# Warm-up matmuls on four signed values from VectorE instead of zeros from GpSimd

**Profiler page.** How to read it: one execution, slowest core, us unless ns; L and a number is a source line. 1 busy time by engine, 2 the same in 40 slices (tenths; PEclk the granted TensorE clock), 3 DMA queues, 4 the chain that set the end, 5 groups by cost and what they waited for, 6 DMA issues and landing times.

```text
span 121.2 us, 1784 instructions; the slowest of 8 cores (120.0 to 121.2 us)
## 1 busy us (share of the span) xinstructions
PE 114.5 (94%) x678; PEld 89.0 (73%) x678; DVE 50.0 (41%) x136; ACT 55.7 (46%) x112; POOL 33.2 (27%) x71
## 2 busy tenths in 40 slices
PE   6999999999999999999999999999999999999730
PEld 6978888888889888888888988888758468374100
DVE  0548930000001950000005995884067095197851
ACT  4232663754100586316111024794129848477670
POOL 1000075758000095004400030000024036063970
PEclk9999888888888888888888888888888888888886
DMA  4899999998600000000000000000000004004035
GB/s 101 192 291 326 311 318 307 279 293 201 264 0 5 0 0 0 0 0 3 5 0 0 5 3 0 0 0 0 0 0 0 5 0 151 24 0 173 0 135 211
DMA packets 5960, 10.92 MB, mean 90 GB/s; under 512 B 576, under 2 KB 704, under 8 KB 5952
## 3 DMA queue, kind: packets, MB, share of 16 engines
q1 hardware_dynamic: 5808, 10.55, 29.0%
q10 hardware_dynamic: 144, 0.26, 0.6%
HBM read 8.72 MB, written 2.10 MB: 89 GB/s over the span
## 4 chain that ended last, share of the span: by engine, by line
PE 91%; POOL 4%; DVE 1%; issue 1%; POOLq 1%
PE ring L316 7%; PE gram L294 7%; PE ring L276 7%; PE ring L278 7%; PE ring L277 7%; PE ring L318 7%; PE ring L317 7%; PE ring L385 4%; PE ring L325 4%; PE ring L258 4%; PE ring L260 3%; PE ring L259 3%; PE gram L277 3%; PE ring L377 3%; PE gram L276 3%; PE ring L378 3%
## 5 line engine op out<-in xcount | busy, mean ns | idle before, releaser
L316 PE MATMUL ring<-lang_hi,hT_hi 128*128 128x512 f32 x32 | 14.2, 444 | 0.0
L317 PE MATMUL ring<-lang_lo,hT_hi 128*128 128x512 f32 x32 | 13.9, 433 | 0.0
L318 PE MATMUL ring<-lang_hi,hT_lo 128*128 128x512 f32 x32 | 13.9, 433 | 0.0
L436 ACT ACTIVATE zT<-ring 128x512 f32<-128x512 f32 x12 | 6.7, 599 | 11.8 <-PE ring L278 9.4
L635 DVE TENSOR_TENSOR lang_lo<-ring,lang_hi 128x512 fp32r<-128x512 f32 x4 | 2.7, 682 | 21.8 <-ACT lang_hi L436 21.8
L780 DVE BATCH_NORM_STATS2 st<-ring 128x6 f32<-128x512 f32 x8 | 5.5, 690 | 13.0 <-PE ring L325 13.0
L660 DVE TENSOR_TENSOR D<-gram,small_in 128x256 f32<-128x256 f32 x4 | 1.6, 419 | 22.0 <-PE gram L294 22.0
L940 POOL TENSOR_TENSOR neg_m<-zero_eps,mv 128x1 f32<-128x1 f32 x11 | 2.6, 237 | 27.4 <-DVE mv L788 27.4
L316 PEld LDWEIGHTS ring<-lang_hi,hT_hi 128*128 128x128 f32 x32 | 7.0, 218 | 4.3 <-issue 2.0
L456 ACT ACTIVATE scale_cols<-scale_turned 32x128 f32<-32x128 f32 x16 | 4.9, 306 | 9.8 <-DVE scale_turned L669 9.5
L294 PEld LDWEIGHTS gram<-zT 128*64 128x64 f32 x256 | 8.7, 155 | 0.8 <-issue 0.8
(11 more groups left out here) (106 smaller groups left out, 261.0 us busy)
## 6 DMA issues: line engine op xcount, KB each, us to landing
stage<-xT SPq DMA_DIRECT2D x8, 256.0 KB, 8.1
stage<-x SPq DMA_DIRECT2D x2, 1024.0 KB, 10.0
out<-stage SPq DMA_DIRECT2D x7, 256.0 KB, 2.1
stage<-w_langT SPq DMA_DIRECT2D x4, 256.0 KB, 6.5
stage<-w_gravT SPq DMA_DIRECT2D x4, 256.0 KB, 7.8
stage<-w_v SPq DMA_DIRECT2D x4, 256.0 KB, 6.6
stage<-w_oT SPq DMA_DIRECT2D x4, 256.0 KB, 7.0
bias_b<-bias SPq DMA_DIRECT2D x1, 256.0 KB, 12.4
```

Of the source, the lines that this page charges most:

```text
L316: pe.matmul(fill_bank(n), hT_hi[b][:, c, sl], M_hi[:, c, :], start=c == 0, stop=False)
L317: pe.matmul(fill_bank(n), hT_hi[b][:, c, sl], M_lo[:, c, :], start=False, stop=False)
L318: last = pe.matmul(fill_bank(n), hT_lo[b][:, c, sl], M_hi[:, c, :], start=False, stop=c == DC - 1)
L436: act.activation(dst, fill_bank(n), ACT.Copy).then_inc(taken, 1)
```

**Timings so far.**

| What | Value |
|---|---|
| Profiled execution, its own time | 123.0 us |
| Its span on the slowest core (core 1) | 121.2 us |
| Spans of the 8 cores | 120.0 to 121.2 us |
| Granted TensorE clock, mean of each core | 0.821 to 0.826 |
| TensorE matmuls busy | 114.5 us (94%) |
| VectorE, ScalarE, GpSimd busy | 50.0, 55.7, 33.2 us |
| Chain that ended last | PE 91%, POOL 4%, DVE 1% |
| Warm-up matmuls on that chain (L385) | 4% |

**Reference program.**

```python
def reference(x, adj, W_lang, W_grav, W_V, W_O, gate_logit, log_sigma, bias):
    # x: 128 graphs x 64 nodes x 512; adj: 64x64 (also the mask of layer 0)
    z_l, z_g, v = x @ W_lang.T, x @ W_grav.T, x @ W_V.T
    zn = z_l / max(norm(z_l), EPS)
    A_l = maximum(zn @ zn.T, 0) * not_eye
    d2 = maximum(sq + sq.T - 2 * z_g @ z_g.T, 0)          # sq = sum(z_g * z_g)
    A_g = exp(-d2 / (2 * sigma**2)) * not_eye             # sigma = exp(log_sigma)
    K = w_l * row_stochastic(A_l * adj) + (1 - w_l) * row_stochastic(A_g * adj)
    x = layernorm(x + (K @ v) @ W_O.T)                    # w_l = sigmoid(gate_logit)
    W = adj * adj
    return layernorm(x + einsum('bnf,nm->bmf', x, W) + bias)
```

**Change tried.** GpSimd's memset of the warm-up tile is gone, and its setup counts are one lower. VectorE sets the tile as the first thing in its program, in four memsets, each of which writes one value to every fourth column. TensorE waits for these four, and then runs 10 warm-up matmuls instead of 11 on that tile as weights and as moving data.

```diff
-WARM_UP = 11
+WARM_UP = 10
...
+        warm_set = sem("warm_set")
...
-        POOL_CONSTANTS, MASK_DONE, W1_DONE = 4, 7, 8
+        POOL_CONSTANTS, MASK_DONE, W1_DONE = 3, 6, 7
...
-            pe.wait_ge(pool_setup, 1)
+            pe.wait_ge(warm_set, 4)
             for n in range(WARM_UP):
                 pe.matmul(ring[0][:, 0:PART], warm[:, :], warm[:, :], start=True, stop=True)
...
+            for n, value in enumerate((1.7320508, -2.6457513, -0.5773503, 3.3166248)):
+                dve.memset(warm[:, :].rearrange("p (c n) -> p n c", n=4)[:, n, :], value).then_inc(warm_set, 1)
             lang_high(0)
...
-            pool.memset(warm[:, :], 0.0).then_inc(pool_setup, 1)
             pool.memset(minus_half[:, :], -0.5).then_inc(pool_setup, 1)
```

**After the run.** The kernel now needs 11.2% less time.

The changed kernel takes 109.1 us where its clock holds on all cores; against the kernel before, measured with it, the ratio is 0.8881 (95% interval 0.8863 to 0.8898), so it is 11.2% faster. One thing is needed to understand the numbers: TensorE's granted clock falls, or does not, for a pair of cores at a time (0 and 1, 2 and 3, ...), and one pair that falls makes the execution about as long as if all had; in this first measurement two of the changed kernel's six executions held on all cores (109.16 and 109.1 us), and four had one pair near 0.82 (121.66 to 122.42 us), while all six of the kernel before took 122.78 to 123.1 us. Over all six executions the medians are 121.84 and 122.94 us, so the 11.2% came here in two executions of six.

A forecast was written before the change was run, and what follows sets the result against it. The prediction took TensorE to bound the kernel. From 123.03 us it took 0.17 for the warm-up's earlier end and added 0.26 for an earlier clock fall, giving 123.1 us, between 122.6 and 123.6.

The forecast's parts named there:

- TensorE bounds the kernel, and what is won there stays won: Whole kernel: the chain of waits is 91% PE, so any shift in the first six microseconds is carried to the end.
- The warm-up starts 0.1 to 0.2 us later: Kernel start: four strided VectorE memsets in a row release TensorE later than GpSimd's one 0.20 us memset, at 0.99 us.
- The ten matmuls end 0.3 us earlier and that is worth 0.17 us: Warm-up's end: 0.3 us more at the low clock holds 0.7 of a matmul, with the 2.4 GHz moment unchanged near 7.3 us.
- The fall of the granted clock comes in either case, and values in the warm-up only bring it sooner, for 0.26 us: Near 10.9 us: real numbers bring the fall perhaps two microseconds sooner, at 0.13 us lost per microsecond.
- The way to faster that the prediction named: Early clock: the fall stays put, or the rise comes earlier with real values; chance of faster 0.24.

**Why the prediction was wrong.**

The main cause of the outcome is TensorE's granted clock after 11 us, and not the start of the kernel. The kernel before fell from 1.00 to 0.81 of full speed near 10.9 us and stayed there; the changed kernel held 1.00 until its matmuls ran out. On a chip where both were run side by side, 42 of 44 pairs of cores ran near 0.82 with the kernel before and 2 of 24 with the changed one, at medians of 122.93 and 109.18 us. The lower clock stretches four matmuls from 0.91 to 1.05 us, and 98 us of them make 13 of the 13.9 us. That the clock makes the difference shows within one execution of the changed kernel with zeros in its warm-up: four cores, whose clock fell, took 120.2 to 121.3 us, and the other four, whose clock held, 106.2 to 106.8 us. The gain doesn't come in every execution: one pair of the changed kernel fell in two of six executions on that chip and in four of six in the first measurement, and each of these took 121.66 to 122.67 us.

- **TensorE bounds the kernel, and what is won there stays won: right.** The last matmul of the large products starts 13.4 us earlier (96.01 against 109.43 us), and the span ends 13.9 us earlier.
- **The warm-up starts 0.1 to 0.2 us later: right, though no row of the kernel before had such a memset on VectorE to go by.** VectorE's four memsets take 0.25 us from 0.84 us, and TensorE begins at 1.15 in place of 0.99 us.
- **The ten matmuls end 0.3 us earlier and that is worth 0.17 us: right in the first half, too large in the second.** The product starts 0.28 us earlier on the slowest core. But on that core TensorE goes from 1.2 to 2.4 GHz no sooner, and the second four matmuls begin at 7.29 against 7.33 us: 0.04 us. (Over the eight cores they begin at 5.88 to 7.29 us, and at 6.21 to 7.33 us before.) On a chip where both kernels held the clock, the changed one took 1.0006 times as long (0.9995 to 1.0018); a gain of 0.17 us would be 0.9984. No gain from the earlier start can be measured.
- **The fall of the granted clock comes in either case, and values in the warm-up only bring it sooner, for 0.26 us: this is the step that failed.** It took the fall for a fixed event of the kernel, whose moment alone could move, and so priced some microseconds of the lower clock. What was at stake was the whole stretch, 98 us, and the sign was the other one: with the changed warm-up ahead of the real data the fall mostly stayed out, and four matmuls took 0.91 us instead of 1.05 from 11 us to the end. The profile of before had one execution, with the fall on all eight cores, and could not show that it is an event that may fail to happen. The way to faster that the prediction named, that the fall stays at its place or the rise comes earlier, stopped short of that, too, and so the range ended far from the result.

What of the change does it is shown less firmly than that the change does it. For the values speaks a chip on which the kernel before mostly held the clock. With zeros through the whole warm-up, 8 of 31 executions fell with eleven matmuls set by GpSimd and 2 of 10 with ten set by VectorE, so the count and the engine alone made no difference that shows. With values right ahead of the product, eleven or five matmuls of them, 0 of 20 fell; with five on values and then five on zeros 1 of 10 did. On the chip where the fall is the rule no part of the change was run alone, so there the count and the engine stand untested beside the values. Why values would hold the clock is open: the thought that the step from zeros to real data sets the fall off was put to a test with 22 matmuls on zeros against 22 on values (111.68 and 111.78 us), on a chip where almost nothing fell, and got no answer. Whether the signs, or four different values, are needed was not tried.

The fall to 0.81 is at the level that the Trainium skill gives for a peak-current limiter (TensorE: Matmul & The Clock Gate, Part 1, "Seeing it yourself"), 13/16 of the clock; whether it is that limiter no run shows. By the same page of the Trainium skill the limiter takes the whole die; here the fall took pairs of cores, in one profiled execution one pair of each die. The same page of the Trainium skill adds that operands which are all zero do not trip it. No run here has zeros alone; zeros ahead of real data did not keep it off (42 of 44 pairs).

**What to carry to other kernels.**

Where all cores run dense matmuls, look at the granted clock from the first microseconds on, for every core and over many executions: a fall to 0.81 near the start cost 11% of the time here (122.93 against 109.18 us), far more than the start itself: without any warm-up the kernel took 110.79 us where the clock held. What the warm-up matmuls multiply is then a thing to try, and it costs nothing that shows here: values in place of zeros left the time at the same clock unchanged (ratio 1.0013, 1.0 to 1.0025). Such a change must be measured beside the kernel before on the same chip, and on more than one, as chips differed between a fall in 1 of 15 and in 11 of 11 executions of the same program.

**What the runs showed of the hardware that was not expected.**

- The granted clock falls by pairs of cores (0 and 1, 2 and 3, 4 and 5, 6 and 7). In the profiled execution with zeros set by VectorE, cores 0, 1, 6 and 7 had 0.821 or 0.822 and the other four 0.984 to 0.992. In every execution recorded, both cores of a pair fell or neither did.
- The same program fell in 8 of 31 executions on one chip, in 1 of 15 on a second and in 11 of 11 on a third.
- In the two profiled executions with a fall it came between 10.4 and 11.5 us and did not come back: core 0 of the one with zeros set by VectorE is at 0.89 from 10.5 to 11.0 us, at 0.81 from 11.0 us on, and its mean over the span is 0.821; the last core to fall in the kernel before is still at 0.95 from 11.2 to 11.5 us. Two pairs in other executions have means of 0.853 to 0.856 and spans of 116.7 to 118.1 us, so their clocks were low for a shorter time; no trace shows when.
- At 0.81 of the clock four matmuls took 1.05 us in place of 0.91, which is 15% more; if the clock alone set the pace it would be 23% (1 / 0.81). What else holds the matmuls at the full clock is open.
- The granted clock does not show the step from 1.2 to 2.4 GHz: in the kernel before it is 1.00 from 5.7 to 6.6 us, where matmuls start 0.41 us apart, and 1.00 from 7.7 to 8.7 us, where they start 0.23 us apart.
- Warm-up matmuls on zeros and on values raise the clock from 1.2 to 2.4 GHz alike. With 22 of them the product starts at 8.75 us (zeros) and at 8.86 us (values) on the slowest core, already at the high level, and the time is 111.68 and 111.78 us:

```profile
8.75 1.17 PE L355 MATMUL ring<-hT_hi,lang_hi 128*128 128x512 f32 x4
...
8.86 1.17 PE L355 MATMUL ring<-hT_hi,lang_hi 128*128 128x512 f32 x4
```
